# Placing rotated queries and keys by 0/1 products on TensorE instead of a DRAM scratch, in a two-layer transformer kernel

### Which function is being tuned?

```python
x = L0_attn_x                                   # (4, 1024, 256)
xn = layernorm(x)
q = rope((xn @ wq.T + bq))                      # 16 heads of 16
k = rope((xn @ wk.T + bk)); v = xn @ wv.T + bv  # 4 key/value heads, each for 4 query heads
attn = softmax(where(causal, -inf, q k^T) / sqrt(16)) v
x = x + attn @ wo.T + bo + xn @ binarized(weight).T + bias
xn = layernorm(x)
x = x + gated_cumulative_mean(xn)               # w_qkv, w_swiglu, w_out
      + gelu_mlp(xn)                            # 4-bit weights, 2048 wide
```

### What does the change do?

The hi and lo parts are no longer stored in DRAM. TensorE multiplies each group of 32 rows of them by a 0/1 matrix, which puts every row at its place in the stack and leaves zeros elsewhere; ScalarE copies the banks into the buffers of queries and keys, and for the keys adds the ones of the two shift rows as a bias. Score products now contract over all 128 partitions. The matrices are a new input of 640 KB. The order of work of the first stage is changed on every engine: GpSimd's additions of the biases go (a product with a row of ones brings them), the rotation's second term is kept in PSUM, and all binarized products come later. The loads of the next stage's weights are issued at the start of the attention stage.

```diff
@@ kept_buffers: no DRAM scratch, no semaphores of its transfers @@
-def load_keys(sp, scratch, kept, c):
-def load_queries(sp, scratch, kept, c, half, pairs, arrived):
+PICK_Q, PICK_K = 0, 2
+PICKS = 10
+ONES_COLUMN = 6
+STACK_BANKS = [[(0, 2), (4, 2), (6, 4)], [(0, 2), (4, 2), (4, 2)]]
+def stacks_copied(c, r):
+    return 2 * ((NR + 1) * c + r + 2)
@@ phase_a1, sync @@
-            sp.wait_ge(k_zero, 3)
-            sp.wait_ge(shift_copied, 16)
-            sp.dma_start(f32(ks[SHIFT:SHIFT + 2, :, :, :]), scratch["shift"]).then_inc(kept["shift_in"], 16)
-            for c in range(NC):
-                for r in range(NR):
...
-                    sp.wait_ge(qh_done, c * NR + r + 1)
-                    sp.dma_start(twice.rearrange("p f s -> f p s"),
-                                 f32(qh[0:rows, c, r, None, :]).to_broadcast([rows, 2, CW])).then_inc(qk_out[c][r], 16)
-                    sp.wait_ge(ql_done, c * NR + r + 1)
-                    sp.dma_start(once, f32(ql[0:rows, c, r, :])).then_inc(qk_out[c][r], 16)
-                    if r == 1:
-                        load_keys(sp, scratch, kept, c)
...
+            load_x(0)
+            sp.dma_start(raw[:, :, :], w0.rearrange("(k p) n -> p k n", p=P)).then_inc(w_in, 16)
+            sp.dma_start(bcol[:, :], bias_cols).then_inc(bias_in, 16)
+            load_rope(0)
+            load_x(1)
+            sp.dma_start(pick_in[:, :, :], picks).then_inc(pick_load, 16)
+            sp.dma_start(wb[:, :, :], w_bin.rearrange("(k p) n -> p k n", p=P)).then_inc(bin_in, 16)
+            load_rope(1)
@@ gpsimd: bias sums and memsets of the keys go, lo_part stays @@
-            add_biases(0)
-            for r in range(NR):
-                lo_part(0, r)
...
+            for c in range(NC):
+                for r in range(NR):
+                    lo_part(c, r)
@@ scalar @@
+            def copy_stack(c, r):
+                cols = slice(c * CW, c * CW + CW)
+                if r:
+                    for i in range(2):
+                        act.wait_ge(stack_ready, stacks_copied(c, r) - 1 + i)
+                        bank = STACK_BANKS[c][r][i]
+                        first = P // 32 * (r - 1) + 2 * i
+                        nc.scalar.activation(qs[:, first:first + 2, cols], ps[:, bank:bank + 2, :], ACT.Copy)\
+                          .then_inc(stack_copied, 1)
+                    return
+                for half in range(2):
+                    for i in range(2):
+                        act.wait_ge(stack_ready, stacks_copied(c, r) - 3 + 2 * half + i)
+                        bank = STACK_BANKS[c][r][i]
+                        nc.scalar.activation(ks[:, half, 2 * i:2 * i + 2, cols], ps[:, bank:bank + 2, :], ACT.Identity,
+                                             bias=bcol[:, ONES_COLUMN + half:ONES_COLUMN + half + 1]).then_inc(stack_copied, 1)
             weights_hi()
             x_hi(0)
             more_weights()
+            act.wait_ge(bias_in, 16)
+            values(0)
+            picks_rounded()
+            hi_part(0, 0)
+            magnitudes()
+            copy_stack(0, 0)
+            hi_part(0, 1)
+            x_hi(1)
+            copy_stack(0, 1)
+            hi_part(0, 2)
+            copy_stack(0, 2)
+            values_by_key(0)
             binarized_hi()
...
             values(1)
+            hi_part(1, 0)
+            copy_stack(1, 0)
+            hi_part(1, 1)
+            copy_stack(1, 1)
             values_by_key(1)
+            hi_part(1, 2)
+            copy_stack(1, 2)
@@ tensor @@
+            def stack(c, r):
+                pe.wait_ge(ql_done, c * NR + r + 1)
+                if (c, r) == (0, 0):
+                    pe.wait_ge(pick_done, 1)
+                    pe.wait_ge(xl_done, KE)
+                    pe.wait_ge(v_done, 1)
...
+                elif (c, r) == (1, 0):
+                    pe.wait_ge(bin_added, 2)
+                    pe.wait_ge(v_done, 2)
+                elif (c, r) == (1, 1):
+                    pe.wait_ge(stack_copied, stacks_copied(1, 0))
+                else:
+                    pe.wait_ge(stack_copied, stacks_copied(1, 1))
+                for half in range(1 if r else 2):
+                    if half:
+                        pe.wait_ge(stack_copied, stacks_copied(c, r) - 2)
+                    for piece, part in enumerate((qh, ql)):
+                        for i in (0, 1, 2, 3) if r else (0, 2, 1, 3):
+                            bank = STACK_BANKS[c][r][i // 2] + i % 2
+                            at = 32 * (i if r else i // 2)
+                            which = (PICK_Q if r else PICK_K + 4 * half + 2 * (i % 2)) + piece
+                            mm_ = nc.tensor.matmul(ps[:, bank, :], pick[at:at + 32, which, :], part[at:at + 32, c, r, :],
+                                                   start=piece == 0, stop=piece == 1)
+                            if piece == 1 and i % 2:
+                                mm_.then_inc(stack_ready, 1)
...
+            pe.wait_ge(fixed, 6)
             turn(0)
-            project(0, range(2))
-            turn_weights()
-            project(0, range(2, 4))
-            turn(1)
-            project(0, range(4, 6))
...
-            for t in range(TC):
-                binarized(0, t)
-            turn_values(0)
-            project(1, range(6))
-            binarized(1, 0)
-            binarized(1, 1)
-            turn_values(1)
+            project(0, range(6))
+            stack(0, 0)
+            turn(1)
+            stack(0, 1)
+            stack(0, 2)
+            project(1, range(4))
+            turn_values(0)
+            turn_weights()
+            project(1, range(4, 6))
+            binarized(0, range(TC))
+            stack(1, 0)
+            stack(1, 1)
+            turn_values(1)
-            pe.wait_ge(qk_in[0], QK_LOADS)
-            pe.wait_ge(rope_done, NC * 3 * NR)
             for i, u, scores in first_maxima():
                 if i >= 2:
                     pe.wait_ge(max_done, i - 1)
+                else:
+                    pe.wait_ge(*((vo_done, 2), (rope_done, NC * 3 * NR))[i])
                 unit_products(nc, kept, scores, 0, u).then_inc(max_ready, 1)
-                if i in BINARIZED_BEHIND:
-                    binarized(1, BINARIZED_BEHIND[i])
+                if i == 3:
+                    stack(1, 2)
+                if i == 5:
+                    binarized(1, range(0, 2))
+                if i == 7:
+                    binarized(1, range(2, 4))
@@ vector @@
             x_lo(0)
             statistics(1)
-            binarize()
-            normalise(1)
-            binarized_lo()
-            dve.wait_ge(const, CONSTS)
-            for r in range(NR):
-                rotate(0, r)
-            x_lo(1)
-            for r in range(NR):
-                rotate(1, r)
+            dve.wait_ge(bias_in, 16)
+            rotate(0, 0)
+            normalise(1)
+            rotate(0, 1)
+            rotate(0, 2)
+            x_lo(1)
+            binarize()
+            rotate(1, 0)
+            binarized_lo()
+            rotate(1, 1)
+            for h in range(2):
+                add_binarized(0, h)
+            rotate(1, 2)
@@ unit_products, and the score products of phase_a2 in the same way @@
-        mm_ = nc.tensor.matmul(scores[:, half, :], qs[0:PAIR, 2 * g + pair, qt * P:qt * P + P],
-                               ks[0:PAIR, half, g, k0:k0 + width],
-                               start=not (one_bank and half), stop=not diagonal)
+        mm_ = nc.tensor.matmul(scores[:, half, :], qs[:, 2 * g + pair, qt * P:qt * P + P],
+                               ks[:, half, g, k0:k0 + width], start=True, stop=not diagonal)
@@ phase_a2, sync @@
+            for i in range(STAGES):
+                load_early(i)
             for n, (g, c) in enumerate(ITEMS):
...
-                if n == 0:
-                    for pairs, arrived in ((FIRST_PAIRS, qk_in), (OTHER_PAIRS, kept["q_in"])):
-                        for half in range(2):
-                            load_queries(sp, scratch, kept, OWN, half, pairs, arrived[OWN])
-                    for i in range(STAGES):
-                        load_early(i)
@@ host @@
+def pick_matrices():
+    out = np.zeros((PICKS, P, P), np.float32)
+    for row in range(P):
+        head, d = divmod(row % 32, D)
+        for piece, way in enumerate("hlh"):
+            out[PICK_Q + "hl".index(way), row, STACK * head + D * piece + d] = 1.0
+        for piece, way in enumerate("hhl"):
+            for half in range(2):
+                out[PICK_K + 4 * half + 2 * head + "hl".index(way), row, STACK * half + D * piece + d] = 1.0
+    return out.transpose(1, 0, 2)
```

More of the change, by code:

```diff
@@ L92, in kept_buffers, with phase_a1 @@
             "vv": sb("vv", [P, KV, TT, 2 * D]), "x1": sb("x1", [P, TT, E]),
[L93 to L100, removed]
-def load_keys(sp, scratch, kept, c):
-    sp.wait_ge(kept["qk_out"][c][0], QK_STORED)
-    for half in range(2):
```

(122 more changed lines are left out.)

155 lines of the change are left out of this document (59 added, 96 removed).

### What did one profiled run look like?

One profiled execution on the slowest core, in us unless ns is written; L12 is line 12 of the kernel. 1 busy time (PEld: TensorE's weight loads), 2 busy tenths in 40 slices (PEclk: granted clock), 3 DMA queues, 4 the chain that ended last, 5 costly groups with the idle time before them and its releaser, 6 DMA issues. The chain is left out here.

```text
span 363.5 us, 4743 instructions; the slowest of 8 cores (358.7 to 363.5 us)
## 1 busy us (share of the span) xinstructions
PE 316.7 (87%) x1758; PEld 221.3 (61%) x1758; DVE 256.0 (70%) x326; ACT 177.8 (49%) x331; POOL 154.3 (42%) x130
## 2 busy tenths in 40 slices
PE   0777888999999999799998857998799977999995
PEld 0457766655545645445444525886678766888884
DVE  6967856669896776953535989699969999931113
ACT  1415110434577775656967732654389913364221
POOL 7135610011432503603312763659544746675430
PEclk9998965569999999969999985999999998999999
DMA  7926798900000101002220201224131110002001
GB/s 196 203 71 171 188 258 212 240 33 1 4 0 22 38 2 59 0 2 60 57 62 0 60 0 52 65 58 104 50 81 57 53 65 2 0 0 60 0 2 58
DMA packets 14618, 24.03 MB, mean 66 GB/s; under 512 B 2770, under 2 KB 5842, under 8 KB 14594
## 3 DMA queue, kind: packets, MB, share of 16 engines
q1 hardware_dynamic: 14596, 23.74, 24.6%
HBM read 19.21 MB, written 4.52 MB: 65 GB/s over the span
## 5 line engine op out<-in xcount | busy, mean ns | idle before, releaser
L586 DVE TENSOR_REDUCE kept_mx<-t_ps 128x2 f32<-128x1024 f32 x64 | 62.9, 1019 | 23.0 <-PE t_ps L568 20.8
L979 ACT ACTIVATE t_pr<-t_ps 128x512 f32<-128x512 f32 (+3 forms) x128 | 49.5, 438 | 45.2 <-PE t_ps L1066 44.0
L1066 PE MATMUL t_ps<-kept_qs,kept_ks 98*128 98x512 f32 (+3 forms) x192 | 63.1, 397 | 2.9 <-ACT t_pr L979 2.1
L568 PE MATMUL t_ps<-kept_ks,kept_qs 96*128 96x512 f32 (+3 forms) x176 | 60.6, 426 | 4.7 <-DVE kept_mx L586 4.4
L943 POOL TENSOR_SCALAR_AFFINE_SELECT t_pr<-t_pr 128x512 f32<-128x512 f32 x32 | 21.5, 672 | 100.3 <-ACT t_pr L979 100.3
L1066 PEld LDWEIGHTS t_ps<-kept_qs,kept_ks 98*128 98x128 f32 x192 | 36.0, 203 | 23.8 <-ACT t_pr L979 15.5
L568 PEld LDWEIGHTS t_ps<-kept_ks,kept_qs 96*128 96x128 f32 x176 | 35.0, 222 | 25.0 <-DVE kept_mx L586 18.2
L1264 POOL TENSOR_TENSOR b_fl<-b_gg,b_fh 128x512 fp32r<-128x512 f32 x23 | 34.9, 1516 | 29.9 <-ACT b_fh L1317 29.7
L976 ACT ACTIVATE t_pr<-t_ps,kept_prefix 128x512 f32<-128x512 f32 x64 | 39.3, 689 | 14.9 <-PE t_ps L1066 14.4
L1044 PE MATMUL t_ps<-t_pr,kept_vv 128*32 128x512 f32 (+3 forms) x384 | 42.6, 517 | 1.8 <-POOL t_pr L943 1.5
L1496 DVE TENSOR_TENSOR b_gg<-b_ps,b_gg 128x512 f32<-128x512 f32 x24 | 16.3, 678 | 35.0 <-ACT b_gg L1310 35.0
(11 more groups left out here) (223 smaller groups left out, 717.1 us busy)
## 6 DMA issues: line engine op xcount, KB each, us to landing
kept_qs<-q_scratch SPq DMA_DIRECT2D x4, 576.0 KB, 7.7
q_scratch<-a_qh SPq DMA_DIRECT2D x4, 512.0 KB, 5.5
early_stage<-in_w_swiglu SPq DMA_DIRECT2D x4, 512.0 KB, 3.9
early_stage<-in_gu_codes SPq DMA_DIRECT2D x8, 256.0 KB, 2.5
early_stage<-in_gu_scales SPq DMA_DIRECT2D x64, 32.0 KB, 2.1
kept_ks<-k_scratch SPq DMA_DIRECT2D x4, 384.0 KB, 5.9
a_xb<-in_x SPq DMA_DIRECT2D x2, 512.0 KB, 7.6
q_scratch<-a_ql SPq DMA_DIRECT2D x4, 256.0 KB, 5.7
```

The source lines that it names most:

```text
L568: mm_ = nc.tensor.matmul(scores[:, half, :], qs[0:PAIR, 2 * g + pair, qt * P:qt * P + P], ks[0:PAIR, half, g, k0:k0 + width], start=not (o ...
L586: return nc.vector.tensor_reduce(dst, scores, AX_X, ALU.max)
L979: nc.scalar.activation(pr[:, k % P_SLOTS, i, off:CW], ps[:, score_bank(G * k + i), off:CW], ACT.Exp, scale=float(D) ** -0.5).then_inc(exp_ ...
L1066: nc.tensor.matmul(ps[:, score_bank(u), off:CW], ks[0:ROWS, i % 2, g, kt * P:kt * P + P], qs[0:ROWS, 2 * g + i // 2, c * CW + off:c * CW + ...
```

### How fast was the old version?

| | us |
|---|---|
| median of 3 runs | 366.94 (365.53 to 368.16) |
| profiled execution, slowest core's span | 363.5 |
| other cores' spans | 358.7 to 363.4 |
| TensorE busy | 316.7 (87%) |
| VectorE busy | 256.0 (70%) |
| ScalarE busy | 177.8 (49%) |
| GpSimd busy | 154.3 (42%) |

### What did the forecast say?

The prediction took the first stage's serial chain over ScalarE, GpSimd and TensorE to delay the maxima and attention: 14 + 2 - 3 = 13 us slower, 380 us, range 369 to 391.

### Did it help?

Slower: a run takes 6.9% more time than it did.

The changed kernel takes 392.18 us (median of 4 runs, 391.96 to 392.83) against 366.88 us: a ratio of 1.0694, interval 1.066 to 1.0728. It is 25.3 us slower. The forecast was 380 us with a range of 369 to 391, so the direction held and the size did not: 13 us were forecast, and the time lies 1.2 us above the range.

What follows compares the result with a forecast made beforehand.

Steps and rivals of the forecast that it cites:

- a serial chain: First stage: ScalarE rounds, GpSimd subtracts, TensorE places, ScalarE copies two banks at a time; sixteen copies, 16 us of ScalarE.
- The round trip through DRAM: Between first stage and attention: little idle time to win, its waits lying mostly under projections and binarized products.
- the price of a key stack: First stage: placed in two halves that wait for each other's banks, about 5.5 us after its subtraction.
- A query stack: First stage: rounding 0.6, subtraction 1.3, placing about 0.9 and copies 2.0, together 4.8 us.
- the maxima start 14 us later: End of first stage: maxima start only after the second key stack and next query stack with values, near 60.5 us.
- the last stack and two more row tiles, 2 us: Stretch of the maxima: this work now falls among them and adds 2 us.
- The low clock: TensorE in the first stage: its new gaps may bring the low clock too; no separate size given.
- 3 us given back: Attention's start: it may open at the full clock, giving back up to 6 us, of which 3 were counted.
- The strongest way to the other side: First stage: stacks overlap enough to end at its old time, full clock gives back 6 us, 361 us; faster by over 1%: 0.10.

### Why the direction was right and the size was not

**The main cause, as forecast: placement on TensorE is a serial chain that stands in front of other work.** With the 0/1 products and their sixteen copies left out (queries and keys zero) the kernel took 363.58 us against 392.18, so placement and its consequences cost 28.6 us, more than the whole loss of 25.3. With all its work kept and the eight maxima units put between the stacks, with the last stack and the last binarized rows behind them, it took 382.70 us, 9.5 less; with the second copy of each pair on VectorE 386.18 us, 6.0 less. In the changed kernel TensorE waits 17.1 us between 20 and 88 us, 14.6 of them for the subtraction or the copies of the keys, and the placing products take 11.4 us. The single gains overlap and are not to be added.

**A second cost is the products that bring the biases.** With these four left out the kernel took 384.89 us, 7.3 less. Against both costs stand gains elsewhere: without placement, but with the bias products, the kernel is 2.7 us faster than the one before.

**The round trip through DRAM had little idle time to give.** The forecast took this from the wait of 1.71 us ahead of the first score product, and that row is what supports it: it is TensorE's only wait for that transfer between 14 and 58 us. The 2.7 us fit it but do not measure it: they are a net of the round trip, the bias products, the moved rows, and the 3.4 us given back in attention.

**The step that failed first: the price of a key stack.** A key stack was put at 5.5 us after its subtraction, for placing and copying in two halves. The first took 7.6 us, from 21.61 to 29.25 us, and the second 7.5, from 55.46 to 62.96 us. Its links do not overlap: placing 1.2 us, two copies 2.12, placing again 2.0 at the low clock, two copies 2.12; the second placing waits until both copies of the first half are done. A query stack was priced well: a pair of copies was put at 2.0 us and took 1.94, and a whole stack at 5 us and took 5.2. So the first half's placement, forecast to be copied at 37 us, was copied at 39.6, 2.6 us late.

**Where it showed first: "the maxima start 14 us later".** They start at 68.40 us, 22.2 later, and 7.9 us after the 60.5 us of the forecast. Of this, 5.4 us had come by the end of the binarized rows and their adds, forecast at about 50 us and done at 55.36: 2.6 us are the late first half; about 2.1 us are the second projections at the low clock from 37.5 to 42 us, where a pair of products took 0.86 instead of 0.47 us from start to start; the rest, 0.6 us, lies among weight transposes, projections, and binarized rows, in which two bias products took 1.05 us each. The clock was 0.50 from 26 to 42 us, behind the waits of the first placement, and 1.00 there in the kernel without placement. The other 2.5 us are the second key stack: put at 5 us, it took 7.5, or 7.4 to the next rounding at 62.85 us. The query stack with the values behind it was put at 5.5 us and took 5.55.

**The other step that failed: "the last stack and two more row tiles, 2 us".** The stretch of the maxima went from 11.35 to 19.6 us, 8.2 more. The two bias products in it took 4.0 us at the low clock, of 6.1 us for all four; with all four left out the whole kernel took 7.3 us less. The forecast named these products and gave them no price. Such a product of single-precision operands, of 512 columns, held TensorE for 1.05 us at the full clock, though only two rows are contracted, where a rounded one of 512 columns and 128 rows held it for 0.23. The Trainium skill, "FP8 and Floating Point Precision", section "TensorE Precision Notes", says that true FP32 takes four passes through the array; the trace agrees, with 4.5 times the time. The rest is the last stack, 1.2 us, and the row tiles, 5.4 instead of 2.9 us, which leaves 0.5 us.

**The low clock: seen as a risk, not put into the sum.** The forecast counted 3 us given back in the net and only said that gaps may bring the low clock too. They did: 0.50 through the maxima. With 32 products that nothing reads set into the gaps the clock stayed at 1.00, the maxima took 12.6 us, and the kernel 388.07 us, 4.1 less. It is a further cause beside the chain, which was about as long at either clock (13.7 and 13.8 us). The 3 us given back in attention were right in size, 3.4 us, and they are there with the placement left out too. The forecast's reason fits the rows: in the first 20 us of attention the granted clock was 0.50 before and 0.79 in the changed kernel. No run changed the clock there alone, so the reason is not shown.

**The strongest way to the other side** was that the stacks overlap and the stage ends at its old time, 361 us. The stage ended 30.5 us later. Even the kernel without any placement reached only 363.58 us.

### What carries over to other kernels?

When a transfer is replaced by work on the engines, lay the chain out link by link, and ask what stands behind each link in each engine's order: work that doesn't depend on it belongs ahead of the waits, in banks of its own. Price every product that the change adds by its number type, and price the stretch behind a gap at the low clock as well as at the full one. A stage that is placed and copied in halves which wait for each other is to be priced as the plain sum of its links. An experiment that leaves work out must be looked at in its own trace first: the substitute can cost time, as the fill with zeros did.

### What did the runs show of the hardware that was not expected?

A fill by GpSimd and VectorE's scaling from SBUF to SBUF did not run side by side. With a fill of 6.93 us started 0.08 us ahead of them, four scalings took 8.85 us instead of 1.98, longer by 6.87 us; with ScalarE filling the same buffer ahead of them they took 1.98. The Trainium skill, "SBUF — State Buffer", section "SBUF: two separate sides", calls the port pair of the two engines an exclusive lock that is held for the whole instruction; the trace agrees, with a delay of the fill's own length. A fill by VectorE was not held up in this way: one of 128x3072 took 2.62 us while GpSimd's fill ran from 2.04 us on, the same pace as one of 128x4096 in 3.47 us without it.

The low granted clock (1.2 instead of 2.4 GHz) followed gaps and outlasted them. In the changed kernel TensorE waited 0.8, 2.2, 4.1 and 1.7 us from 54.6 us on; the clock fell at about 59 us and was 0.50 from 60 to 90 us, though TensorE was 89 to 100% busy in the last 20 of these. Filling the last three gaps kept it at 1.00 to the opening of attention, so here they brought it. Yet without any placement, and with waits of 0.9 us at most, it was 0.50 from 46 to 54 us too, and why is not shown. Another core of the changed kernel had 0.76 over its maxima with the same instructions, so the slowest core's time holds some chance.
